# Two more lookup tables by one-hot product, fewer gathered features, and a new order behind the tables

**Trace summary.** One profiled execution on the slowest core, in us unless ns is written; L12 is line 12 of the kernel. 1 busy time (PEld: TensorE's weight loads), 2 busy tenths in 40 slices (PEclk: granted clock), 3 DMA queues, 4 the chain that ended last, 5 costly groups with the idle time before them and its releaser, 6 DMA issues.

```text
span 103.7 us, 3418 instructions
## 1 busy us (share of the span) xinstructions
PE 89.3 (86%) x1434; PEld 74.3 (72%) x1434; DVE 69.5 (67%) x167; ACT 66.6 (64%) x112; POOL 67.2 (65%) x72
## 2 busy tenths in 40 slices
PE   3939999998999999999988736892899998989990
PEld 3926688776788878787876625871898977869990
DVE  4629999998999999799716774563342743126561
ACT  3415899999999999999797716361523363434340
POOL 3377777777787788777777787777777777400000
PEclk9999999999999999999999999999859999999999
DMA  1999999788569829993212112222122222100000
GB/s 26 248 176 383 349 364 348 251 291 292 159 194 240 305 62 315 347 365 116 57 51 70 44 51 57 55 52 57 51 51 57 60 66 62 52 6 0 0 0 1
DMA packets 7242, 14.85 MB, mean 143 GB/s; under 512 B 1947, under 2 KB 2620, under 8 KB 7228
## 3 DMA queue, kind: packets, MB, share of 16 engines
q1 hardware_dynamic: 4892, 10.18, 30.4%
q0 software_dynamic: 2048, 4.20, 14.7%
q10 hardware_dynamic: 288, 0.27, 1.1%
HBM read 14.64 MB, written 0.00 MB: 141 GB/s over the span
## 4 chain that ended last, share of the span: by engine, by line
PE 40%; POOL 21%; ACT 14%; DMA 10%; issue 9%; POOLq 1%; SPq 1%; DVE 0%; ACTq 0%; DVEq 0%
POOL e_rows L377 21%; PE late L451 12%; PE late L452 11%; DMA table<-in_tbl 8%; ACT eT L754 5%; PE gram L487 5%; ACT table_hi L754 4%; PE late L585 3%; ACT distance L770 3%; PE look L462 2%; DMA e_rows<-in_gathered,idx 2%; ACT onehot L774 2%; POOLq L172 1%; SPq L321 1%; PE gram L627 1%
## 5 line engine op out<-in xcount | busy, mean ns | idle before, releaser
L377 POOL DMA_INDIRECT e_rows<-in_gathered,idx x48 | 49.8, 1038 | 14.6 <-issue 14.0
L451 PE MATMUL late<-onehot,table_hi 128*128 128x512 f32 x84 | 33.9, 404 | 2.7 <-DVE onehot L961 2.0
L452 PE MATMUL late<-onehot,table_lo 128*128 128x512 f32 x84 | 32.9, 392 | 0.0
L961 DVE TENSOR_SCALAR onehot<-ids,row_of_partition 128x512 fp32r<-128x512 int32 x69 | 29.8, 480 | 1.8 <-DMA ids<-in_ids_bcast 1.8
L451 PEld LDWEIGHTS late<-onehot,table_hi 128*128 128x128 f32 x84 | 15.8, 188 | 8.5 <-issue 3.4
L365 POOL DMA_INDIRECT e_rows<-in_gathered,idx_first x16 | 16.5, 1029 | 7.1 <-issue 4.6
L452 PEld LDWEIGHTS late<-onehot,table_lo 128*128 128x128 f32 x84 | 15.8, 188 | 2.9
L487 PE MATMUL gram<-eT 128*32 128x27 f32 x1024 | 13.9, 195 | 4.5 <-issue 4.0
L955 DVE TENSOR_TENSOR table_lo<-table,table_hi 128x384 fp32r<-128x384 f32 (+2 forms) x29 | 15.5, 535 | 2.4 <-ACT table_hi L754 2.4
L487 PEld LDWEIGHTS gram<-eT 128*32 128x32 f32 x1024 | 11.4, 110 | 7.8 <-issue 6.5
L754 ACT ACTIVATE eT<-look 128x512 f32<-128x512 f32 (+1 forms) x18 | 12.0, 676 | 7.5 <-PE look L462 6.4
(11 more groups left out here) (112 smaller groups left out, 112.5 us busy)
## 6 DMA issues: line engine op xcount, KB each, us to landing
table<-in_tbl SPq DMA_DIRECT2D x7, 512.0 KB, 3.8
ids<-in_ids_bcast SPq DMA_DIRECT2D x10, 256.0 KB, 5.6
w_raw<-in_w SPq DMA_DIRECT2D x7, 256.0 KB
table<-in_tbl SPq DMA_DIRECT2D x2, 640.0 KB, 4.3
e_rows<-in_gathered,idx POOLq DMA_INDIRECT x48, 2.9
table<-in_tbl SPq DMA_DIRECT2D x1, 256.0 KB, 2.9
table<-in_tbl ACTq DMA_DIRECT2D x1, 256.0 KB, 6.0
e_rows<-in_gathered,idx_first POOLq DMA_INDIRECT x16, 5.1
```

The source lines that it names most:

```text
L377: pool.indirect_dma_start(out=e_rows[:, c % GROUPS_AHEAD, k, :], out_offset=None, in_=gathered[:, :], in_offset=bass.IndirectOffsetOnAxis( ...
L451: pe.matmul(bank, table_hi[0:KP, i % 2, c, :], hot, start=c == 0, stop=False)
L452: last = pe.matmul(bank, table_lo[0:KP, i % 2, c, :], hot, start=False, stop=c == CHUNKS[i] - 1)
L961: dve.tensor_scalar(onehot[0:KP, n % OH_RING, :], ids[0:KP, i % IDS_RING, :], row0[CHUNKS[i]][0:KP, c:c + 1], None, ALU.is_equal).then_inc ...
```

**Old kernel.**

| | before |
|---|---|
| time, median of 3 runs | 108.21 us (105.92 to 109.8) |
| the profiled execution's own time | 105.51 us |
| its span in the profile | 103.7 us |
| mean granted TensorE clock | 0.984 of full |
| TensorE busy / weight loads | 89.3 / 74.3 us |
| VectorE, ScalarE, GpSimd busy | 69.5, 66.6, 67.2 us |
| moved by DMA | 14.85 MB |
| table products (84 chunks, high and low) | 168 matmuls |
| gathers | 64 |

**Computes.**

```python
e = jnp.stack([tbl_0[ids[:, 0]], tbl_1[ids[:, 1]], ...], axis=1)           # 512 x 26 x 128
combined = jnp.concatenate([dense_features[:, None, :], e], axis=1)        # 512 x 27 x 128
interactions = jnp.einsum('bfd,bgd->bfg', combined, combined)
z = jnp.concatenate([dense_features, interactions[:, iu, ju]], axis=1)     # 351 pairs
h = jnp.concatenate([z, r_dense_features], axis=1)
h = jnp.maximum(h @ W_top1 + b_top1, 0.0)      # 512 units
h = jnp.maximum(h @ W_top2 + b_top2, 0.0)      # 256 units
y = h @ W_top3
```

**Modification.** Features 12 and 8 (1,250 rows each, ten chunks) become the eighth and the tenth of twelve one-hot tables. Fourteen features stay gathered. The first fourteen gathers hold samples 0 to 127 as before; the rest of the gathered rows are laid out in one line, by blocks of 32 samples (the last block as two of 16), feature after feature, and cut into 42 gathers of 128 rows, whatever block they fall in. That makes 56 gathers in 15 groups of four or two, and a group's copy by ScalarE goes in parts. The dense part comes in transposed from the host, so its four transposes and the PSUM bank go, and its high part is copied behind the tables instead of between them. Two more early groups are transposed between the tables, and behind the tables the order of transposes, pair products and layers is new on TensorE, ScalarE and VectorE.

```diff
-ONE_HOT = [1, 9, 10, 11, 2, 15, 5, 21, 22, 25]
+ONE_HOT = [1, 9, 10, 11, 2, 15, 5, 12, 21, 8, 22, 25]
...
+GROUP = 4
+GATHERS = TILES * NG
+FIRST = NG
+GROUPS = [range(a, min(a + GROUP, FIRST)) for a in range(0, FIRST, GROUP)]
+FIRST_GROUPS = len(GROUPS)
+GROUPS += [range(a, min(a + GROUP, GATHERS)) for a in range(FIRST, GATHERS, GROUP)]
...
+BLOCKS = [(b, UNIT) for b in range(P, B - UNIT, UNIT)] + [(b, UNIT // 2) for b in range(B - UNIT, B, UNIT // 2)]
...
-AFTER_TABLE = {2: 0, 3: 1, 4: 2, 5: 3, 7: 4, 9: 5}
+AFTER_TABLE = {2: 0, 3: 1, 4: 2, 5: 3, 7: 4, 9: 5, 10: 6, 11: 7}
...
-                    sp.dma_start(x_rows[:, :, :], dense.rearrange("(t p) d -> p t d", p=P)).then_inc(x_in, 16)
+                    sp.dma_start(x_T[:, :], dense).then_inc(x_in, 16)
...
@@ tensor
                 if i in AFTER_TABLE:
                     turn_group(AFTER_TABLE[i])
-                if i == 1:
-                    turn_dense()
-            turn_group(6)
+            turn_group(8)
             gram_chunk(0)
             gram_chunk(1)
             gram_chunk(2)
-            turn_group(7)
             gram_chunk(3)
             gram_chunk(4)
-            turn_group(8)
             gram_chunk(5)
+            gram_chunk(6)
             turn_pairs(0)
-            gram_chunk(6)
+            gram_chunk(7)
             turn_group(9)
-            gram_chunk(7)
             layer1_dense(0)
-            turn_group(10)
             gram_chunk(8)
             turn_pairs(1)
+            turn_group(10)
             gram_chunk(9)
-            turn_group(11)
             layer1_pairs(0)
             gram_chunk(10)
-            turn_group(12)
             gram_chunk(11)
             layer2_first_half(0)
-            turn_group(13)
+            turn_group(11)
             gram_chunk(12)
             turn_pairs(2)
+            turn_group(12)
+            layer1_rows_2()
             gram_chunk(13)
-            turn_group(14)
-            layer1_rows_2()
-            turn_last(0)
+            turn_group(13)
             gram_chunk(14)
             turn_h1(2, range(N1))
-            turn_last(1)
+            turn_group(14)
             gram_chunk(15, range(CHUNK_Q // 2))
@@ scalar
+            def group(g):
+                wait_look_full(act, ("group", g))
+                for b, width, f0, f1, a in group_parts(g):
+                    last = copy(eT[:, b:b + width, 1 + f0:1 + f1],
+                                look[:, LOOK["group", g] % 2, a:a + (f1 - f0) * width].rearrange(
+                                    "d (f b) -> d b f", f=f1 - f0))
+                last.then_inc(look_act, 1)
...
                 if i == 2:
-                    wait_look_full(act, ("dense",))
-                    bank = look[:, LOOK["dense",] % 2, :]
-                    copy(eT[:, :, 0], bank)
-                    copy(x_hi[:, :], bank).then_inc(x_hi_ready, 1)
+                    act.wait_ge(x_in, 16)
+                    copy(eT[:, :, 0], x_T[:, :]).then_inc(x_ready, 1)
...
             w_split(3)
+            copy(x_hi[:, :], x_T[:, :]).then_inc(x_hi_ready, 1)
@@ vector
             dots_chunk(3)
+            dots_chunk(4)
             flip_tile(0)
-            dots_chunk(4)
+            dots_chunk(5)
+            dots_chunk(6)
             w_split(3)
-            dots_chunk(5)
+            dve.wait_ge(x_hi_ready, 1)
+            dve.tensor_tensor(x_lo[:, :], x_T[:, :], x_hi[:, :].bitcast(F32), ALU.subtract).then_inc(x_lo_ready, 1)
```

More of the change, by code:

```diff
@@ L45, with group_parts, group_of_row, landings @@
 NCK = B // UNIT
[L46 to L50, removed]
+GROUP = 4
[4 more added lines that the diff above has]
+GROUPS += [range(a, min(a + GROUP, GATHERS)) for a in range(FIRST, GATHERS, GROUP)]
+LAST_GROUP = len(GROUPS) - 1
+BLOCKS = [(b, UNIT) for b in range(P, B - UNIT, UNIT)] + [(b, UNIT // 2) for b in range(B - UNIT, B, UNIT // 2)]
+def group_parts(g):
+    if g < FIRST_GROUPS:
+        return [(0, P, GROUPS[g].start, GROUPS[g].stop, 0)]
+    first, stop = (GROUPS[g].start - FIRST) * P, (GROUPS[g].stop - FIRST) * P
+    parts = []
+    for b, width in BLOCKS:
+        at = (b - P) * NG
+        a, z = max(first, at), min(stop, at + width * NG)
+        if a < z:
+            assert (a - at) % width == 0 and (z - at) % width == 0
+            parts.append((b, width, (a - at) // width, (z - at) // width, a - first))
+    return parts
+def group_of_row(row):
+    return max(g for g in range(len(GROUPS)) for b, width, _, _, _ in group_parts(g) if b <= row < b + width)
+def landings(g, k):
+    return len([h for h in range(g + 1) if h % GROUPS_AHEAD == g % GROUPS_AHEAD and k < len(GROUPS[h])])
 NG_COL = NF
@@ L125, in pieces_split @@
     return sum(len(p) for p in pieces[:i]) + len([p for p in pieces[i] if c is None or p[0] <= c])
-AFTER_TABLE = {2: 0, 3: 1, 4: 2, 5: 3, 7: 4, 9: 5}
+AFTER_TABLE = {2: 0, 3: 1, 4: 2, 5: 3, 7: 4, 9: 5, 10: 6, 11: 7}
 W_PIECES = {i: [] for i in range(NOH)}
-W_PIECES.update({9: list(range(7))})
+W_PIECES.update({NOH - 1: list(range(7))})
 W_LOADS = sum(len(k) for k in W_PIECES.values()) + 2
[L138 to L141, removed]
+LOOK_ORDER = [("group", c) for c in AFTER_TABLE.values()]
+LOOK_ORDER += [("group", 8), ("turn", 0), ("group", 9), ("turn", 1), ("group", 10), ("layer2", 0)]
+LOOK_ORDER += [("group", 11), ("turn", 2), ("group", 12), ("group", 13), ("h1", 2), ("group", 14)]
 LOOK = {what: n for n, what in enumerate(LOOK_ORDER)}
-assert [k[1] for k in LOOK_ORDER if k[0] == "group"] == list(range(NCK + 1))
+assert [k[1] for k in LOOK_ORDER if k[0] == "group"] == list(range(len(GROUPS)))
 def look_on_act(what):
@@ L179, in build @@
         idx_first = sb("idx_first", [P, FIRST], I32)
-        idx_parts = sb("idx_parts", [P, 2, NCK * GROUP - FIRST], I32)
-        idx = sb("idx", [P, NCK * GROUP], I32)
+        idx_parts = sb("idx_parts", [P, 2, GATHERS - FIRST], I32)
+        idx = sb("idx", [P, GATHERS], I32)
         ids = sb("ids", [P, IDS_RING, B], I32)
         row0 = {c: sb(f"row_of_partition_{c}", [P, c]) for c in sorted(set(CHUNKS))}
-        x_rows = sb("x_rows", [P, TILES, P])
+        x_T = sb("x_T", [P, B])
         e_rows = sb("e_rows", [P, GROUPS_AHEAD, GROUP, P])
@@ L214, in build @@
         h1_lo = onehot[:, 2:4, :].rearrange("p a (k b) -> p (a k) b", b=HB)
-        h1_rows = x_rows[:, :, :].rearrange("p t d -> p (t d)")
+        h1_rows = x_T
         y = sb("y", [P, TILES])
@@ L251, in build @@
         look_dve = sem("look_dve")
+        x_ready = sem("x_ready")
         x_hi_ready = sem("x_hi_ready")
+        x_lo_ready = sem("x_lo_ready")
         w_sum = sem("w_sum")
@@ L369, in _ @@
                 ).then_inc(gather_in[n], 16)
[L370 to L373, removed]
+            for g in range(FIRST_GROUPS, len(GROUPS)):
+                if g >= GROUPS_AHEAD:
+                    wait_look_full(pool, ("group", g - GROUPS_AHEAD))
+                if g == FIRST_GROUPS:
                     pool.wait_ge(idx_ready, 1)
-                for k in range(GROUP):
-                    n = c * GROUP + k
+                for k, n in enumerate(GROUPS[g]):
                     pool.indirect_dma_start(
-                        out=e_rows[:, c % GROUPS_AHEAD, k, :], out_offset=None, in_=gathered[:, :],
+                        out=e_rows[:, g % GROUPS_AHEAD, k, :], out_offset=None, in_=gathered[:, :],
                         in_offset=bass.IndirectOffsetOnAxis(ap=idx[:, n:n + 1], axis=0)
-                    ).then_inc(gather_in[n % len(gather_in)], 16)
-        eT_flat = eT[:, :, :].rearrange("d b s -> d (b s)")
+                    ).then_inc(gather_in[g % GROUPS_AHEAD * GROUP + k], 16)
         def h1_bank(n):
@@ L414, in late_layer2 @@
                 return gram[:, 0, CHUNK_Q // 2:CHUNK_Q // 2 + H2 // P, :].rearrange("b q n -> b (q n)")
-            return look[:, LOOK[("group", NCK) if t == 2 else ("h1", 2)] % 2, 0:H2]
+            return look[:, LOOK[("group", LAST_GROUP) if t == 2 else ("h1", 2)] % 2, 0:H2]
         @block.tensor
@@ L429, in late_bank @@
                 return late[:, n % 2, :]
[L431 to L437, removed]
             def one_hot_product(i):
@@ L455, in one_hot_product, with turn_group @@
                 last.then_inc(late_full, 1)
[L457 to L471, removed]
+            def turn_group(g):
+                bank = look_bank(("group", g))
+                for k in range(len(GROUPS[g])):
+                    pe.wait_ge(gather_in[g % GROUPS_AHEAD * GROUP + k], 16 * landings(g, k))
+                    last = pe.transpose(bank[:, k * P:(k + 1) * P], e_rows[:, g % GROUPS_AHEAD, k, :], ident[:, :])
                 last.then_inc(look_full, 1)
@@ L477, in gram_chunk @@
                     wait_late_done(pe, ("table", NOH - 1))
-                    wait_look_done(pe, ("dense",))
+                    pe.wait_ge(x_ready, 1)
                     pe.wait_ge(pads_ready, 1)
-                wait_look_done(pe, ("group", max(n, FIRST // GROUP - 1) if quads[0] == 0 else n + 1))
```

(48 more changed lines are left out.)

**Predicted.** TensorE was taken to set the end throughout. Written sum: 9.4 + 0.5 - 5.4 = +3.5 us on the 103.7 us span; with two taken off, about 1.3 us over the 108.2 us median: 109.5 us, range 105.3 to 113.0.

**Outcome.** New time over old: 1.0574, so slower.

| | before | after |
|---|---|---|
| time, median of 10 runs each | 108.27 us (105.92 to 110.14) | 113.1 us (111.83 to 114.18) |
| ratio, with 95% interval | | 1.0574 (1.047 to 1.0679) |
| the profiled execution's own time | 105.51 us | 112.63 us |
| its span | 103.7 us | 110.5 us |
| mean granted TensorE clock | 0.984 | 0.969 |

The change makes the kernel slower: the fastest of the ten executions after (111.83 us) lies above the slowest of the ten before (110.14 us).

A forecast was written before the change was run, and what follows sets the result against it.

The forecast's parts named there:

- 9.4 us for forty products: Table stage on TensorE: two added tables of ten chunks, 20 x 2 products of 0.24 us, cost 9.4 us.
- 0.5 us of stretching: The 0.5 us added in the sum beside the 9.4 us of table products.
- four fewer: TensorE: four dense-part transposes go, with eight of gathered rows; 12 x 0.11 to 0.15, say 1.5 us saved.
- five and a half for each table: Table stage: VectorE and ScalarE get about 5.5 us more per table; the stage may stretch by 10 us or more.
- 2.5 us of waiting: Behind the tables: TensorE waits for gathers only 2.5 us, taken off for eight fewer gathers.
- 1.4 us of lower clock: Stretch behind the gather wait: mean clock 0.83 over 8.00 us costs about 1.4 us, taken off.
- about 10 us earlier: GpSimd: with eight gathers removed, the gather chain ends about 10 us earlier, long before the gathers are wanted.
- 5.4 us in all: Total taken off: 2.5 us gather waits, 1.4 us lower clock and 1.5 us for twelve transposes.
- The issue gaps I expect to stay: Inside the pair products: 4.0 us of issue gaps stay, since these products now stand in a longer row.
- The strongest way to the other side: Issue gaps vanish, coming from the gathers' traffic, and the stage stretches only 9 us: about 104.5 us; chance of faster 0.22.
- The two microseconds taken off for the median: Timed median lies above the profiled execution, perhaps through gather delays that would now be hidden: two us off.

**Why the prediction was wrong.**

The forecast was 109.5 us (105.3 to 113.0), with the largest chance (0.43) on less than 2% either way; measured were 113.1 us, 4.5% more at the median and 5.7% more in the ratio.

**The main cause: two more tables on the engine that sets the end.** Taken from the kernels in which one or two of the parts were undone, the two tables cost about 9.1 us ahead of the pair products, eight fewer gathers give back 5.0 us, and the new order behind the tables costs about 2.1 us. The first pair product starts at 61.56 us instead of 52.81 us, 8.75 us later. With the order behind the tables put nearly back it starts at the same place (61.54 us) and the kernel still takes 109.64 us, 3.0% more than before (1.4% to 4.5%). With the two tables cut to one chunk of 128 rows each the median falls from 113.1 to 108.83 us in the new order, and from 109.64 to 106.42 us in nearly the old one; more could hardly come of it, since the transposes ahead of the first pair product then wait for their gathers (0.30 and 0.18 us). This step was right in size in the prediction: 9.4 us for forty products, plus 0.5 us of stretching, less about 0.6 us for the transposes of the dense part; the start moved by 8.75 us. Two details of it were off. Two transposes more and not four fewer stand ahead of the first pair product (34 instead of 32), and VectorE and ScalarE got 8.5 and 8.3 us more work in the table stage for both tables together, where five and a half for each table was estimated.

**What eight fewer gathers are worth: near in size, in the order of the kernel before.** The prediction took back 2.5 us of waiting and 1.4 us of lower clock. With eight gathers left out of the kernel before, nothing else changed, the span is 98.7 us instead of 103.7 us (ratio 0.952, 0.935 to 0.969): 5.0 us, and as much at the median. The wait for the gather went. That the clock term came back is not shown: the mean clock was 1.00 in the fastest of these executions and 0.95 to 0.98 in the other three, and the kernel before reaches 1.00 as well, with spans of 103.9 to 104.8 us.

**A gather chain that ends "about 10 us earlier": 3.3 us, without harm.** The last gather starts at 85.48 us instead of 88.74 us, since up to the pair products a gather starts every 1.58 us and not every 1.39 us. TensorE still waits for none of them behind the tables.

**The step that failed: taking the gathers' gain over into a kernel with another order.** The sum took off 5.4 us in all, 4.8 of them behind the tables when about 0.6 us for the dense transposes are left to the table stage. Measured there were 1.7 us: from the first pair product to the start of the last chunk 37.0 us instead of 38.7 us, although 14 transposes of gathered rows had left this stretch (36 before, 22 after). In nearly the old order, with all twelve tables, the same stretch takes 34.9 us, and the median is 3.5 us lower. The prediction read the new list of items only for which gathers it wants and when; it did not read what stands directly behind what. Two things differ between the orders:

- Three groups are transposed directly in front of their chunk, so TensorE waits for ScalarE's copies: 0.75, 0.76 and 0.53 us. The wait for a gather had moved into a wait for a copy. With these transposes put one item earlier the waits shrink from 2.3 to 0.3 us, the stretch by 1.8 us and the median by 2.1 us.
- The time at the lower clock. Seven chunks of pair products stand in a row. From 64.6 to 72.2 us TensorE is busy 3.69 of 7.60 us, and from 70.7 to 77.6 us the granted clock is 0.51, that is the lower of its two levels (1.2 instead of 2.4 GHz): the products of the first layer's dense part stand 0.21 us apart instead of 0.12 us before the change. In nearly the old order the lower level lasts 3.5 us and not 6.9. Over all executions the mean clock is 0.94 to 0.97 with the new order (12 executions) and 0.97 to 1.00 with nearly the old one (4). That the row brings the lower clock is argued and not shown: with five of the row's seven chunks halved, the clock behind it was no better (0.89).

The waits for instructions inside the pair products are not part of the order's price: they sum to 4.1 us in the new order and to 4.3 us in nearly the old one. How much of the price is clock and how much the copies is not told apart to the end: the run without the waits for copies had a still lower clock over the stretch (0.85 against 0.91).

**A slip in the sum.** The terms as written, 9.4 + 0.5 - 5.4, give +4.5 us and not +3.5. Added rightly, the forecast would have been about 110.5 us, still 2.6 us under the measured median. Of the 3.3 us by which the span was missed, 1.0 is this slip; the rest is the 3.1 us taken off too much behind the tables, less 0.5 us at the start of the pair products and 0.3 us in the tail.

**"The issue gaps I expect to stay": right.** They were 4.0 us of PE's waits and are 3.3 us, with one of 0.82 us beside them that belongs to them by its place, 127 matmuls ahead of the next, though the profile puts it down to ScalarE. Their cause, TensorE waiting for its instructions, was not known then: 127 matmuls stand between two gaps, and each gap ends 1.3 to 1.5 us after a 16 KB packet of instructions has landed. With 160 of the row's 448 pair products left out, the row is 4.6 us shorter, 29 ns for each where they follow each other every 15.6 ns, and the gaps fall to 0.5 us.

**The strongest way to the other side, gaps that vanish with the gathers' traffic: did not happen.** With eight gathers left out of the kernel before, the gaps were 4.5 us.

**The two microseconds taken off for the median: about right in size, by luck as far as the record shows.** The profiled executions differ by 112.63 - 105.51 = 7.1 us, the medians by 4.8 us. The reason given, gather delays that would be hidden, is not shown: with eight gathers left out of the kernel before, its executions still run from 100.57 to 104.66 us.

So the sum by measured terms is 103.7 us, less 5.0 us for the gathers, plus about 9.1 us for the tables (61.54 - 52.43 us, the start of the pair products with and without them at equally few gathers), plus 2.1 us for the order (37.0 against 34.9 us of the stretch): 109.9 us, 0.6 us from the 110.5 us measured. The other parts of the change (the gathers laid out in one line, the copies in parts, the dense part transposed by the host) were not taken out singly; what they cost or give lies inside these terms.

**What to carry to other kernels.**

A gain that is read off as a wait is kept only if nothing else is ready to end last in its place: read the new order of items for what stands directly in front of what (a product behind the transposes and the copy that feed it), and not only for which resource has become free. An exchange of a paced, hidden resource (gathers on GpSimd) for work on the engine that sets the end (table products) has to be priced at the full time of that engine, here 9 us against 5. Many tiny instructions in a row can be bound by the loading of instructions and not by the engine; equal counts between gaps, with the instruction queue's packets beside them, show it. Here fewer pair products shrank the gaps (from 3.3 to 0.5 us with 160 left out); transposes set between the chunks did not (4.3 us in nearly the old order).

**What the runs showed of the hardware.**

TensorE's instructions came in packets of 16 KB, each worth some 127 matmuls with their weight loads, at best every 3.3 to 3.6 us while it waited for them; a row of matmuls of 15.6 ns uses one up in 2.0 us. The time lost depends on where the edges of these packets fall: 36 fewer table products in front of the row raised the gaps at them from 4.1 to 5.9 us, and the mean clock of the stretch fell from 0.91 to 0.83, so that 18 chunks less saved 4.3 us at the median where the stage alone had become 6.0 us shorter.

A gather of 128 rows on GpSimd started every 1.29 us behind the tables; up to the first pair product it was one every 1.39 us in the kernel before, 1.49 us in the same with eight gathers left out, and 1.58 us with twelve tables, for a reason that is not shown.

The granted clock differs from one execution to the next of the same kernel, and the time with it: of 13 executions of the kernel before on one chip the fastest had a span of 103.9 us at a mean clock of 1.00, the slowest 109.5 us at 0.938. The mean clock does not tell all of it: four of them at 0.984 have spans of 104.8 to 107.0 us.
